# A fifth looked-up group, and one bank of each late step handed from VectorE to ScalarE and GpSimd, in a bilinear-interaction tower

## The chip, the cores and the metric

The kernel runs on one core of one Trainium2 chip. The metric is the device time of one launch in microseconds, the median of several runs. The profile is of one further execution; its span runs from the first to the last instruction.

## The reference

For each of 512 samples, 40 embedding rows of 32 floats are fetched from 40 tables (27 of the tables have 1000 or 1250 rows, the others 12,500 or 125,000). Every pair of fields (i, j), i < j, 780 in all, has its own 32x32 matrix W: the row of field i is multiplied by W and then, by dot product, with the row of field j. The 780 scalars of a sample go through a dense layer to 16 numbers, a layer norm, and a small tower of three layers.

```python
xi = x[:, idx_i, :]; xj = x[:, idx_j, :]          # x: 512 x 40 x 32
t = jnp.einsum('bpe,pef->bpf', xi, W)
p = jnp.einsum('bpf,bpf->bp', t, xj)
h = p @ dense_w + dense_b
out = (h - mu) * rsqrt(var + 0.001) * gamma + beta
h = relu(concat([out, dense_ctx]) @ W_top1 + b_top1)
y = relu(h @ W_top2 + b_top2) @ W_top3
```

## The kernel before

**Groups and steps.** The 40 fields are put in 10 groups of four; a group's embeddings, turned so that 4 x 32 features lie on 128 partitions and the 512 samples on the free axis, are one slice `xT[:, J, :]`. The pairs are taken group against group: 55 steps (J, I) with I <= J, in the order J outer, I inner. `FIRST[J]` is the step (J, 0); FIRST is 0, 1, 3, 6, 10, 15, 21, 28, 36, 45. A step with I = J is called diagonal here: steps 0, 2, 5, 9, 14, 20, 27, 35, 44 and 54.

**One step.** `make_t(s)` (L410, matmuls at L427): TensorE multiplies each of the four 32-row parts of `xT[:, I]` by its weights, each result 128x512 in a PSUM bank of its own. The part q = 0 always goes to the bank `SHARED`; the three others (two in a diagonal step) go to three banks that alternate between even and odd steps (`side(s)`). `multiply(s)` (L311): VectorE multiplies the shared bank by `xT[:, J]` into `prod` (L318, 128x512), then the others in one instruction (L323, 128x1536, or 128x1024 in a diagonal step). `sum_step(s)` (L432, matmuls at L438): TensorE sums `prod` with the dense weights into one accumulating bank. Since fp32 matmuls are issued as two passes, a step is eight passes at L427 and eight at L438 (six and six in a diagonal one).

**Order.** TensorE's order is written out: make_t(s), perhaps a `turn`, then sum_step(s-2), make_t(s+1), and so on. make_t(s) waits until VectorE has multiplied the shared bank of step s-1 (L424), since there is only one such bank; sum_step(s) waits for both products of step s (L436). `prod` has three buffers.

**Where the embeddings come from.** Before, `LOOKED` = 4 groups, the 16 smallest fields, are looked up: `ids_looked` comes by DMA to all partitions (L187), ScalarE makes it fp16 (`halve_ids`, L237), VectorE compares it with row numbers to one-hot planes (`make_hot`, L308, one instruction for each chunk of 128 table rows), ScalarE splits the table's low bytes (`spread_low`, L247), and TensorE multiplies the planes with the table (`look_up`, 4 matmuls at L392 and 8 at L399 a chunk). ScalarE then keeps the two PSUM banks in `xT` (`keep_looked`, L255 and L256). The chunks are 8, 8, 10 and 10. VectorE may be six one-hot planes ahead (`HOTS`). Within the last looked-up group make_t(0) is put before its last five chunks and make_t(1) before its last two. The six other groups are fetched: GpSimd issues 16 indirect DMAs for each (L223, 96 in all, in its own queue), and TensorE turns a fetched group (`turn`, four transposes, L407) behind make_t of the step FIRST[J] - 1, into the bank that this diagonal step leaves free; ScalarE copies it to `xT` (`keep_turned`, L261).

**SyncE's queue.** For each looked-up group its ids (1 MB) and table (640 KB), from the third on after ScalarE is done with the ids two groups before; then the first of six parts of the weights `w_nat` (L194), four DMAs of the dense weights (L198), the identity, the other five parts, and what the tower needs.

**The end.** After sum_step(54) the layer norm and the tower run, about 17 us of short steps on all engines.

Of the kernel before, what the change touches and what calls it, by code (L numbers as in the profile page):

```python
# [9 lines left out]
P = 128  # L10
# [5 lines left out]


SMALL = 1280
LOOKED = 4
FETCHED = G - LOOKED  # L20

BANKS = 7
SHARED = 3
# [9 lines left out]
def build(nc, chunks, ids_looked, ids_fetched, small, tables, rowid_in, w_nat, w_dense, dense_b, gamma, beta, ctx_in,  # L33
# [7 lines left out]
    with ExitStack() as ctx:  # L41
        def sb(name, shape, dt=fp32):
            return ctx.enter_context(nc.sbuf_tensor(name, shape, dt))
# [4 lines left out]
        def sem(name):  # L48
            return ctx.enter_context(nc.semaphore(name))
# [7 lines left out]

        table = sb("table", [P, LOOKED, R, C, E])
        low = sb("low", [P, 2, PLANES, R, C, E], bf16)
        ids_raw = sb("ids_raw", [P, 2, R * B], i32)  # L60
        ids_half = sb("ids_half", [P, 2, R * B], fp16)
        hot = sb("hot", [P, HOTS, R, B], bf16)
# [3 lines left out]

        w1_sb = sb("w1_sb", [P, P])
        w2_sb = sb("w2_sb", [P, L1, N2])
        a1 = sb("a1", [P, L1, B])
        a2 = sb("a2", [P, L2, B])  # L70
        y_sb = sb("y_sb", [P, P])
        hT = sb("hT", [P, B])
# [35 lines left out]
        x_kept = sem("x_kept")  # L108
        t_ready = sem("t_ready")
        prod_ready = sem("prod_ready")  # L110
        summed = sem("summed")
        h_copied = sem("h_copied")
        centred_ready = sem("centred_ready")
# [42 lines left out]
        part_of_row = [next(k for k in range(W_PARTS) if row < rows_of_part(k).stop) for row in range(NBR)]  # L156

        hot_before = [sum(chunks[:k]) for k in range(LOOKED)]
        turn_at = {FIRST[J] - 1: J for J in range(LOOKED, G)}

        CONSTS = 16 * 4
# [8 lines left out]


        def looked_banks(k):
            return [(5, 6), (0, 1), (4, 5), (2, H_BANK)][k]

        def l1_engine(c):
            return "act" if c % 2 == 0 else "dve"
# [39 lines left out]
        @block.gpsimd  # L216
        def _(pool):

            pool.wait_ge(ids_in, 16)
            for k in range(FETCHED):  # L220
                for t in range(BT):
                    for r in range(R):
                        pool.indirect_dma_start(  # L223
                            emb[:, k, t, r * E:(r + 1) * E], None, tables[k * R + r],
                            bass.IndirectOffsetOnAxis(ap=ids_sb[:, k * R + r, t:t + 1], axis=0),
                        ).then_inc(gathered[k], 16)

        @block.scalar
        def _(act):
            def halve_ids(k):  # L230

                act.wait_ge(ids_raw_in[k], 16)
                if k >= 2:

                    act.wait_ge(hot_ready, hot_before[k - 1])
                n = R * B // 2 if k == 0 else R * B
                act.activation(ids_half[:, k % 2, 0:n], ids_raw[:, k % 2, 0:n], ACT.Copy).then_inc(ids_ready, 1)  # L237

            def spread_low(k):

                act.wait_ge(table_in[k], 16)
                if k >= 2:

                    act.wait_ge(hot_used, hot_before[k - 1])
                n = chunks[k]
                for i, scale in ((1, 256.0), (0, 1.0)):
                    act.activation(low[:, k % 2, i, :, 0:n, :], byte(k, i)[:, :, 0:n, :], ACT.Copy,  # L247
                                   scale=scale).then_inc(low_ready, 1)

            def keep_looked(k):  # L250
                words = xT[:, k, :].bitcast(u16).rearrange("p (b two) -> p b two", two=2)
                halves = xT[:, k, :].bitcast(bf16).rearrange("p (b two) -> p b two", two=2)

                act.wait_ge(hot_used, hot_before[k] + chunks[k])
                act.activation(halves[:, :, 1], t_ps[:, looked_banks(k)[0], :], ACT.Copy)  # L255
                act.activation(words[:, :, 0], t_ps[:, looked_banks(k)[1], :], ACT.Copy).then_inc(x_kept, 1)  # L256

            def keep_turned(J):

                act.wait_ge(turned, J - LOOKED + 1)  # L260
                act.activation(xT[:, J, :], t_ps[:, spare(FIRST[J] - 1), :], ACT.Copy).then_inc(x_kept, 1)  # L261

            act.wait_ge(memset_done, 1)
            act.activation(std[:, 0:1], eps[:], ACT.Sqrt)
            halve_ids(0)
            spread_low(0)
            halve_ids(1)
            spread_low(1)
            for k in range(LOOKED):
                if k + 2 < LOOKED:  # L270
                    halve_ids(k + 2)
                    spread_low(k + 2)
                keep_looked(k)
            for J in range(LOOKED, G):
                keep_turned(J)

            act.wait_ge(top_in, TOP)

            act.wait_ge(centred_ready, 1)
            act.activation(sq[:].rearrange("p t d -> p (t d)"), t_ps[:, 6, 0:BT * D], ACT.Square).then_inc(squared, 1)  # L280

            act.wait_ge(var_ready, 1)
            act.activation(std[:], var[:], ACT.Sqrt, bias=eps[:], scale=1.0 / D).then_inc(std_ready, 1)

            act.wait_ge(cat_turned, 1)
            act.activation(catT[:, BH:], t_ps[:, 3, 0:BH], ACT.Identity, bias=bcol[:], scale=gcol[:]).then_inc(catT_act, 1)
            for c in range(0, L1, 2):

                act.wait_ge(l1_ready, c + 1)
                act.activation(a1[:, c, :], t_ps[:, c, :], ACT.Relu, bias=b1_sb[:, c:c + 1]).then_inc(a1_act, 1)  # L290

            act.wait_ge(l2_ready, 1)
            act.activation(a2[:, 0, :], t_ps[:, 4], ACT.Relu, bias=b2_sb[:, 0:1]).then_inc(a2_act, 1)

            act.wait_ge(l2_ready, 3)
            act.activation(a2[:, 1, BH:], t_ps[:, 6, 0:BH], ACT.Relu, bias=b2_sb[:, 1:2]).then_inc(a2_act, 1)

            act.wait_ge(y_ready, 1)
            act.activation(y_sb[:], hT_ps[:, 0:P], ACT.Copy).then_inc(y_kept, 1)

        @block.vector
        def _(dve):
# [8 lines left out]
            def multiply(s):  # L311
                J, I = STEPS[s]

                dve.wait_ge(t_ready, 2 * s + 1)
                if I == 0:

                    dve.wait_ge(x_kept, J + 1)
                dve.tensor_tensor(prod[:, s % PRODS, 0, :], t_ps[:, SHARED, :], xT[:, J, :],  # L318
                                  ALU.mult).then_inc(prod_ready, 1)
                n = len(others(s))  # L320

                dve.wait_ge(t_ready, 2 * s + 2)
                dve.tensor_tensor(prod[:, s % PRODS, 1:1 + n, :], t_ps[:, side(s):side(s) + n, :],  # L323
                                  xT[:, J:J + 1, :].to_broadcast([P, n, B]), ALU.mult).then_inc(prod_ready, 1)
# [54 lines left out]
        def _(pe):  # L379
            def look_up(k, chunk):  # L380
                if chunk == 0:

                    pe.wait_ge(table_in[k], 16)
                    if k == 2:

                        pe.wait_ge(x_kept, 1)
                n = hot_before[k] + chunk
                first, last_one = chunk == 0, chunk == chunks[k] - 1

                pe.wait_ge(hot_ready, n + 1)  # L390
                for r in range(R):
                    pe.matmul(t_ps[r * E:(r + 1) * E, looked_banks(k)[0], :], upper(k)[:, r, chunk, :], hot[:, n % HOTS, r, :],  # L392
                              start=first, stop=last_one)
                for i in (1, 0):
                    if first:

                        pe.wait_ge(low_ready, PLANES * k + 2 - i)
                    for r in range(R):
                        last = pe.matmul(t_ps[r * E:(r + 1) * E, looked_banks(k)[1], :], low[:, k % 2, i, r, chunk, :],  # L399
                                         hot[:, n % HOTS, r, :], start=first and i == 1, stop=last_one and i == 0)  # L400
                last.then_inc(hot_used, 1)
# [8 lines left out]
            def make_t(s):  # L410
                J, I = STEPS[s]
                row = ROWS_OF[J] + I
                if s == 0 or part_of_row[row] != part_of_row[row - 1]:

                    pe.wait_ge(w_in[part_of_row[row]], 16)
                if I == min(J, 1):

                    pe.wait_ge(x_kept, J + 1)
                if s < 2:

                    pe.wait_ge(x_kept, s + 2)
                if s >= 1:

                    pe.wait_ge(prod_ready, 2 * (s - 1) + 1)  # L424
                for q in [0] + others(s):
                    rows = slice(q * E, (q + 1) * E)
                    last = pe.matmul(t_ps[:, bank(s, q), :], w_sb[rows, row, :], xT[rows, I, :], start=True, stop=True)  # L427
                    if q == 0:
                        last.then_inc(t_ready, 1)
                last.then_inc(t_ready, 1)  # L430

            def sum_step(s):  # L432
                J, I = STEPS[s]
                row = ROWS_OF[J] + I

                pe.wait_ge(prod_ready, 2 * s + 2)  # L436
                for q in [0] + others(s):
                    last = pe.matmul(hT_ps[q * E:q * E + D, :], wd_sb[:, row * R + q, :], prod[:, s % PRODS, q, :],  # L438
                                     start=s == (0 if q < R - 1 else 1), stop=s == (NS - 1 if q < R - 1 else NS - 2))
# [139 lines left out]
```

## Time and profile before

| | us |
|---|---|
| median of 3 runs | 178.96 (178.82 to 180.0) |
| the profiled execution, its own time | 179.57 |
| its span | 177.8 |
| TensorE busy | 159.5 (90%) |
| VectorE busy | 150.4 (85%) |
| ScalarE busy | 29.3 (17%) |
| GpSimd busy | 93.4 (53%) |

The span has three stages: the look-up up to about 40 us, the steps up to 160.5 us, and the tower. In rows of the trace, PE is TensorE's matmuls, PEld its weight loads, DVE VectorE, ACT ScalarE, POOL GpSimd and SPq SyncE's queue. A row of the timeline gives the start, the duration, engine, line, operation and the number of instructions merged into it; the bracket says how long the engine was idle before and what released it. TensorE's granted clock is 1.00 in every stretch.

### The profile page before, as it was taken

To read this page: it belongs to the slowest core of one execution; us is meant where nothing else is said; L and a number is where in the kernel's file an instruction comes from. 1 tells how busy PE (TensorE), PEld (TensorE's weight loads), DVE (VectorE), ACT (ScalarE), POOL (GpSimd) and SP (SyncE) were. 2 spreads that over 40 slices of the span, in tenths; PEclk is the share of its full clock that TensorE was granted. 3 is DMA by queue.
4 is the path that set the end of the run, shared out by engine and by line. 5 is a ranking of instruction groups with operands and counts; after the bars stand their busy time and mean duration, and the time that the engine had idled before them with its cause. 6 is when DMAs were issued, how large, how long until landed. Compare 5 with 4: busy or idle time off the path is not lost.

```text
span 177.8 us, 3138 instructions
## 1 busy us (share of the span) xinstructions
PE 159.5 (90%) x1366; PEld 46.8 (26%) x1366; DVE 150.4 (85%) x161; ACT 29.3 (17%) x36; POOL 93.4 (53%) x100
## 2 busy tenths in 40 slices
PE   0189999999999999999999999999999999989794
PEld 0024444322112212212112211221112111116362
DVE  1588999768999998998999899989998999983410
ACT  3397993020001001001001000100001000001411
POOL 0477777777777777777777777777600000000000
PEclk9999999999999999999999999999999999999999
DMA  4999999996211111101010110111000000000000
GB/s 203 337 421 420 388 218 193 354 376 140 26 17 11 18 13 13 15 15 15 11 15 15 14 14 12 15 15 15 11 7 0 0 0 4 0 0 0 0 4 0
DMA packets 9381, 14.86 MB, mean 84 GB/s; under 512 B 5140, under 2 KB 7448, under 8 KB 8728
## 3 DMA queue, kind: packets, MB, share of 16 engines
q1 hardware_dynamic: 6296, 13.08, 22.4%
q0 software_dynamic: 3072, 1.58, 6.1%
q8 instruction: 11, 0.18, 0.4%
q14 instruction: 2, 0.02, 0.0%
HBM read 14.65 MB, written 0.00 MB: 82 GB/s over the span
## 4 chain that ended last, share of the span: by engine, by line
DVE 52%; PE 38%; DMA 3%; ACT 2%; issue 1%; SPq 1%; DVEq 0%; ACTq 0%
DVE prod L323 36%; DVE prod L318 16%; PE t_ps L427 10%; PE t_ps L399 10%; PE t_ps L392 5%; PE t_ps L438 4%; PE t_ps L500 4%; DMA table<-small 3%; PE t_ps L407 2%; ACT low L247 1%; PE t_ps L492 1%; PE t_ps L477 1%; ACT a L290 0%; PE t_ps L483 0%; PE t_ps L470 0%
## 5 line engine op out<-in xcount | busy, mean ns | idle before, releaser
L223 POOL DMA_INDIRECT emb<-tbl,ids_sb x96 | 93.2, 970 | 34.7 <-issue 29.0
L323 DVE TENSOR_TENSOR prod<-t_ps,xT 128x1536 f32<-128x1536 f32 (+1 forms) x55 | 90.8, 1651 | 0.0
L427 PE MATMUL t_ps<-xT,w_sb 32*128 32x512 f32 x420 | 62.7, 639 | 4.2 <-DVE prod L318 0.7
L438 PE MATMUL t_ps<-prod,wd_sb 128*16 128x512 f32 x420 | 57.6, 597 | 0.8 <-DVE prod L323 0.4
L318 DVE TENSOR_TENSOR prod<-t_ps,xT 128x512 f32<-128x512 f32 x55 | 37.6, 683 | 6.0 <-PE t_ps L427 5.8
L427 PEld LDWEIGHTS t_ps<-xT,w_sb 32*128 32x128 f32 x420 | 17.2, 182 | 52.3 <-DVE prod L318 39.1
L308 DVE TENSOR_SCALAR hot<-ids_half,rowid 128x2048 bf16<-128x2048 f16 x36 | 24.9, 758 | 2.0 <-PE t_ps L399 1.4
L399 PE MATMUL t_ps<-hot,low 128*32 128x512 bf16 x288 | 24.0, 407 | 0.8 <-ACT low L247 0.8
L392 PE MATMUL t_ps<-hot,table 128*32 128x512 bf16 x144 | 15.8, 414 | 8.6 <-DMA table<-small 8.3
L261 ACT ACTIVATE xT<-t_ps 128x512 f32<-128x512 f32 x6 | 3.6, 598 | 92.1 <-PE t_ps L407 92.1
L438 PEld LDWEIGHTS t_ps<-prod,wd_sb 128*16 128x16 f32 x420 | 7.2, 94 | 39.1 <-issue 30.2
L399 PEld LDWEIGHTS t_ps<-hot,low 128*32 128x32 bf16 x288 | 8.1, 103 | 10.5 <-issue 2.1
L247 ACT ACTIVATE low<-table 128x1024 bf16<-128x1024 uint8 (+1 forms) x8 | 8.9, 1154 | 2.2 <-DMA table<-small 1.5
L392 PEld LDWEIGHTS t_ps<-hot,table 128*32 128x32 bf16 x144 | 4.2, 102 | 14.6 <-DMA table<-small 8.3
L500 PE MATMUL t_ps<-a,w_sb 128*128 128x256 f32 (+1 forms) x24 | 7.2, 454 | 0.7 <-ACT a L290 0.7
L237 ACT ACTIVATE ids_half<-ids_raw 128x2048 f16<-128x2048 int32 (+1 forms) x4 | 6.8, 1698 | 4.4 <-DMA ids_raw<-ids_looked 4.4
L500 PEld LDWEIGHTS t_ps<-a,w_sb 128*128 128x128 f32 x24 | 4.5, 190 | 3.8 <-issue 1.9
L255 ACT ACTIVATE xT<-t_ps 128x512 bf16<-128x512 f32 x4 | 3.0, 747 | 10.7 <-PE t_ps L399 10.7
L280 ACT ACTIVATE sq<-t_ps 128x64 f32<-128x64 f32 x1 | 0.2, 223 | 26.6 <-PE t_ps L477 26.6
L376 DVE TENSOR_SCALAR a<-t_ps,b_sb 128x256 f32<-128x256 f32 x1 | 0.5, 484 | 4.8 <-PE t_ps L500 4.8
L335 DVE CAST ids_half<-ids_raw 128x1024 f16<-128x1024 int32 x1 | 0.7, 695 | 4.2 <-DMA ids_raw<-ids_looked 4.2
L407 PE MATMUL t_ps<-ident,emb 128*128 128x128 f32 x24 | 3.9, 286 | 0.0
(37 smaller groups left out, 26.0 us busy)
## 6 DMA issues: line engine op xcount, KB each, us to landing
ids_raw<-ids_looked SPq DMA_DIRECT2D x4, 1024.0 KB, 8.1
w_sb<-w_nat SPq DMA_DIRECT2D x5, 576.0 KB, 19.6
table<-small SPq DMA_DIRECT2D x4, 640.0 KB, 9.2
wd_sb<-w_dense SPq DMA_DIRECT2D x4, 440.0 KB
emb<-tbl,ids_sb POOLq DMA_INDIRECT x96, 2.4
w_sb<-w_nat SPq DMA_DIRECT2D x1, 640.0 KB
w_sb<-w SPq DMA_DIRECT2D x1, 512.0 KB
cat<-ctx_in SPq DMA_DIRECT2D x4, 32.0 KB
```

What stands on the lines that cost most here:

```text
L223: pool.indirect_dma_start(emb[:, k, t, r * E:(r + 1) * E], None, tables[k * R + r], bass.IndirectOffsetOnAxis(ap=ids_sb[:, k * R + r, t:t ...
L237: act.activation(ids_half[:, k % 2, 0:n], ids_raw[:, k % 2, 0:n], ACT.Copy).then_inc(ids_ready, 1)
L247: act.activation(low[:, k % 2, i, :, 0:n, :], byte(k, i)[:, :, 0:n, :], ACT.Copy, scale=scale).then_inc(low_ready, 1)
L308: dve.tensor_scalar(hot[:, n % HOTS].rearrange("p r b -> p (r b)"), ids_half[:, k % 2], rowid[:, c:c + 1], None, ALU.is_equal).then_inc(ho ...
L318: dve.tensor_tensor(prod[:, s % PRODS, 0, :], t_ps[:, SHARED, :], xT[:, J, :], ALU.mult).then_inc(prod_ready, 1)
L323: dve.tensor_tensor(prod[:, s % PRODS, 1:1 + n, :], t_ps[:, side(s):side(s) + n, :], xT[:, J:J + 1, :].to_broadcast([P, n, B]), ALU.mult). ...
L392: pe.matmul(t_ps[r * E:(r + 1) * E, looked_banks(k)[0], :], upper(k)[:, r, chunk, :], hot[:, n % HOTS, r, :], start=first, stop=last_one)
L399: last = pe.matmul(t_ps[r * E:(r + 1) * E, looked_banks(k)[1], :], low[:, k % 2, i, r, chunk, :], hot[:, n % HOTS, r, :], start=first and ...
L407: last = pe.transpose(t_ps[:, spare(FIRST[J] - 1), t * P:(t + 1) * P], emb[:, J - LOOKED, t, :], ident[:])
L427: last = pe.matmul(t_ps[:, bank(s, q), :], w_sb[rows, row, :], xT[rows, I, :], start=True, stop=True)
L438: last = pe.matmul(hT_ps[q * E:q * E + D, :], wd_sb[:, row * R + q, :], prod[:, s % PRODS, q, :], start=s == (0 if q < R - 1 else 1), stop ...
L500: last = pe.matmul(dst, w2_sb[:, k, c * P:(c + 1) * P], a1[:, k, cols], start=k == 0, stop=k == L1 - 1)
```

## The change

`LOOKED` becomes 5: a fifth group (four tables of 1250 rows, 10 chunks) is looked up, with its ids, its table, its one-hot planes and ten more calls of `look_up`; 80 indirect DMAs are left of 96, and five turns of six (that behind step 9 goes). The banks of the look-up and the waits on `x_kept` are adapted, and make_t(0) and make_t(1) now stand within the fifth group.

From step `LATE` = 31 on (24 steps) VectorE no longer multiplies the shared bank. ScalarE copies it to one of two SBUF buffers `moved`; GpSimd multiplies `moved` by `xT[:, J]` into `prod`; make_t(s) waits for ScalarE's copy of step s-1 in place of VectorE's product, and for VectorE's other product of step s-2; sum_step(s) waits for VectorE and for GpSimd. The turns for groups 8 and 9 (behind steps 35 and 44) are copied by ScalarE between its copies of the shared bank. `a1` of the tower shares the memory of the one-hot planes.

```diff
-LOOKED = 4
+LOOKED = 5
...
+        moved = sb("moved", [P, 2, B])
...
-        a1 = sb("a1", [P, L1, B])
+        a1 = hot[:, 0:2].rearrange("p h r b -> p (h r b)").bitcast(fp32).rearrange("p (c b) -> p c b", b=B)
...
+        LATE = FIRST[7] + 3
+        def early_units(s):
+            return 2 * min(s, LATE) + max(s - LATE, 0)
...
-            return [(5, 6), (0, 1), (4, 5), (2, H_BANK)][k]
+            return [(5, 6), (0, 1), (4, 5), (0, 1), (2, H_BANK)][k]
...
+            for s in range(LATE, NS):
+                J, I = STEPS[s]
+                pool.wait_ge(moved_ready, s - LATE + 1)
+                pool.tensor_tensor(prod[:, s % PRODS, 0, :], moved[:, (s - LATE) % 2, :], xT[:, J, :],
+                                   ALU.mult).then_inc(prod_pool, 1)
...
             for J in range(LOOKED, G):
-                keep_turned(J)
+                if FIRST[J] - 1 < LATE:
+                    keep_turned(J)
+            for s in range(LATE, NS):
+                act.wait_ge(t_ready, 2 * s + 1)
+                if s - LATE >= 2:
+                    act.wait_ge(prod_pool, s - LATE - 1)
+                act.activation(moved[:, (s - LATE) % 2, :], t_ps[:, SHARED, :], ACT.Copy).then_inc(moved_ready, 1)
+                if s in turn_at:
+                    keep_turned(turn_at[s])
...
-                dve.tensor_tensor(prod[:, s % PRODS, 0, :], t_ps[:, SHARED, :], xT[:, J, :],
-                                  ALU.mult).then_inc(prod_ready, 1)
+                if s < LATE:
+                    dve.tensor_tensor(prod[:, s % PRODS, 0, :], t_ps[:, SHARED, :], xT[:, J, :],
+                                      ALU.mult).then_inc(prod_ready, 1)
...
-                    if k == 2:
-                        pe.wait_ge(x_kept, 1)
+                    if k in (2, 3):
+                        pe.wait_ge(x_kept, k - 1)
...
-                    pe.wait_ge(x_kept, s + 2)
-                if s >= 1:
+                    pe.wait_ge(x_kept, 4)
+                if 1 <= s <= LATE:
                     pe.wait_ge(prod_ready, 2 * (s - 1) + 1)
+                if s > LATE:
+                    pe.wait_ge(moved_ready, s - LATE)
+                    pe.wait_ge(prod_ready, early_units(s - 1))
...
-                pe.wait_ge(prod_ready, 2 * s + 2)
+                pe.wait_ge(prod_ready, early_units(s + 1))
+                if s >= LATE:
+                    pe.wait_ge(prod_pool, s - LATE + 1)
```

## Rows read from the trace of the kernel before

**Rows 1.** The chain that ended last, by line, share of the span.

```profile
DVE prod L323 36%; DVE prod L318 16%; PE t_ps L427 10%; PE t_ps L399 10%; PE t_ps L392 5%; PE t_ps L438 4%; PE t_ps L500 4%; DMA table<-small 3%; PE t_ps L407 2%; ACT low L247 1%; PE t_ps L492 1%; PE t_ps L477 1%; ACT a L290 0%; PE t_ps L483 0%; PE t_ps L470 0%
```

**Rows 2.** Look-up; steps 31-53: length, busy us (x count) per engine, clock, DMA, GB/s.

```profile
16.30:31.00 14.70, 14.70 (x277) 7.03 (x270) 14.70 (x24) 10.98 (x12) 11.35 (x12) 1.00 1.03 284
...
105.58:157.64 52.06, 49.68 (x373) 10.99 (x366) 51.16 (x47) 1.19 (x2) 17.21 (x19) 1.00 0.05 7
```

**Rows 3.** The timeline of VectorE, steps 28 and 29.

```profile
98.78 0.69 DVE L318 TENSOR_TENSOR prod<-t_ps,xT 128x512 f32<-128x512 f32 x1 [0.54 <-PE t_ps L427]
99.39 1.75 DVE L323 TENSOR_TENSOR prod<-t_ps,xT 128x1536 f32<-128x1536 f32 x1
101.06 0.68 DVE L318 TENSOR_TENSOR prod<-t_ps,xT 128x512 f32<-128x512 f32 x1
```

**Rows 4.** The timeline of TensorE, turn 7 to make_t(29), and make_t(31).

```profile
96.06 0.65 PE L407 MATMUL t_ps<-ident,emb 128*128 128x128 f32 x4
96.64 1.05 PE L438 MATMUL t_ps<-prod,wd_sb 128*16 128x512 f32 x8
97.62 1.14 PE L427 MATMUL t_ps<-xT,w_sb 32*128 32x512 f32 x8
98.69 1.05 PE L438 MATMUL t_ps<-prod,wd_sb 128*16 128x512 f32 x8
99.68 1.14 PE L427 MATMUL t_ps<-xT,w_sb 32*128 32x512 f32 x8
...
104.05 1.14 PE L427 MATMUL t_ps<-xT,w_sb 32*128 32x512 f32 x8
```

**Rows 5.** The timeline of the look-up, TensorE and VectorE.

```profile
14.82 17.52 DVE L308 TENSOR_SCALAR hot<-ids_half,rowid 128x2048 bf16<-128x2048 f16 x26 [0.32 <-PE t_ps L399]
...
16.30 0.60 PE L399 MATMUL t_ps<-hot,low 128*32 128x512 bf16 x8
...
30.55 0.60 PE L399 MATMUL t_ps<-hot,low 128*32 128x512 bf16 x8
...
31.66 0.40 PE L392 MATMUL t_ps<-hot,table 128*32 128x512 bf16 x3 [0.30 <-issue]
```

**Rows 6.** The timeline of ScalarE: ids converted, table spread, the last keep.

```profile
14.98 1.93 ACT L237 ACTIVATE ids_half<-ids_raw 128x2048 f16<-128x2048 int32 x1 [0.49 <-DMA ids_raw<-ids_looked]
...
22.99 2.43 ACT L247 ACTIVATE low<-table 128x1280 bf16<-128x1280 uint8 x2
...
38.79 0.74 ACT L255 ACTIVATE xT<-t_ps 128x512 bf16<-128x512 f32 x1 [8.15 <-PE t_ps L399]
```

**Rows 7.** Line 194: SyncE's DMAs of the weights: ns min/median/max, first and last start us.

```profile
L194 SPq DMA_DIRECT2D w_sb<-w_nat x6: 432/434/468, 13.5 to 18.3; - x6
```

**Rows 8.** The timeline of VectorE around diagonal steps 5 and 9.

```profile
46.88 0.68 DVE L318 TENSOR_TENSOR prod<-t_ps,xT 128x512 f32<-128x512 f32 x1
...
48.78 0.69 DVE L318 TENSOR_TENSOR prod<-t_ps,xT 128x512 f32<-128x512 f32 x1
...
55.57 0.68 DVE L318 TENSOR_TENSOR prod<-t_ps,xT 128x512 f32<-128x512 f32 x1
...
57.93 0.69 DVE L318 TENSOR_TENSOR prod<-t_ps,xT 128x512 f32<-128x512 f32 x1 [0.54 <-PE t_ps L427]
```

**Rows 9.** The timeline at the last step, TensorE.

```profile
159.51 1.04 PE L438 MATMUL t_ps<-prod,wd_sb 128*16 128x512 f32 x6 [0.42 <-DVE prod L323]
```

**Rows 10.** Groups by line and form: busy us, mean ns, idle before.

```profile
L261 ACT ACTIVATE xT<-t_ps 128x512 f32<-128x512 f32 x6 | 3.6, 598 | 92.1 <-PE t_ps L407 92.1
```

**Rows 11.** GpSimd: three gathers of the timeline, and the first 80 by line 223.

```profile
6.15 1.22 POOL L223 DMA_INDIRECT emb<-tbl,ids_sb  x1 [5.71 <-DMA ids_sb<-ids_fetched]
...
20.20 1.02 POOL L223 DMA_INDIRECT emb<-tbl,ids_sb  x1 [0.30 <-issue]
...
98.62 0.94 POOL L223 DMA_INDIRECT emb<-tbl,ids_sb  x1 [0.30 <-issue]
...
L223 POOL DMA_INDIRECT emb<-tbl,ids_sb x80: 940/944/1404, 6.2 to 107.4; - x80
```

More of the change, by code:

```diff
@@ L110, in build @@
         prod_ready = sem("prod_ready")
+        prod_pool = sem("prod_pool")
+        moved_ready = sem("moved_ready")
         summed = sem("summed")
```

## The prediction

> **What bounds the kernel now.** I read the chain first, then the busy time of two stretches, then the timelines inside them. In the chain [rows 1] VectorE's two products hold 52% of the span, TensorE's look-up (L399, L392) 15%. The stretches tell the two stages apart [rows 2]: in the look-up TensorE is busy for all of 14.70 us; in steps 31 to 53 VectorE is busy 51.16 of 52.06 us, TensorE 49.68. So VectorE bounds the steps, but TensorE stands close behind, and that is what the reader has to take from these rows: whatever is taken from VectorE, the steps can only fall to TensorE's own pace.
>
> VectorE's pace is 52.06/23 = 2.26 us a step. Of it the large product takes 101.06 - 99.39 = 1.67 [rows 3], the shared one the other 0.59. TensorE's pace can be read where it runs without a wait, behind a turn [rows 4]: sum_step 97.62 - 96.64 = 0.98, make_t 98.69 - 97.62 = 1.07, together 2.05 us; the next two starts (98.69, 99.68) repeat it. A turn costs 96.64 - 96.06 = 0.58.
>
> **The fifth group, on the path.** Between 16.30 and 30.55 lie 22 chunks: 14.25/22 = 0.648 us each, TensorE without a gap [rows 2, 5]. Ten more chunks are 10 x 0.648 = 6.48 us in front of the steps. Each of its other costs needs a cover:
> - VectorE makes ten more planes at 17.52/26 = 0.674 [rows 5]. That is 0.026 slower than TensorE, so it loses 0.26 us of a lead of up to six planes (about 3.9 us): nothing. Without that lead it would cost just these 0.26.
> - ScalarE converts the fifth ids (1.93 us) and spreads the table (2.43 us). It idles 8.15 us before the keep at 38.79 [rows 6], just ahead of the point where the new chunks want both: nothing. The keep of the fifth group stands at the end as that of the fourth did.
> - SyncE issues two more DMAs (1.66 MB) ahead of the weights, the first once ScalarE has converted the third ids, at 14.98 + 1.93 = 16.9 us [rows 6]. With two issues of some 0.4 the weights then start near 17.7 in place of 13.5 [rows 7], 4.2 later, and all that is queued behind them as well. But all their users, make_t and sum_step, come 6.48 later, and the chain has no wait for a weight now [rows 1]: what was in time stays in time, by 2.3 us more. Nothing; the uncovered price would be at most the 4.2.
> - TensorE gets 240 more instructions. The look-up shows one gap of 0.30 that the profile puts to issue [rows 5]; another may come: 0 to 0.30, I take 0.15.
>
> The gathers: the 80th starts at 107.4 [rows 11]. While the look-up lasts a gather takes 1.02 us in place of 0.94, with 0.30 between, so 6.48 us more of look-up delay the rest by about five times 0.08. GpSimd is free near 107.4 + 0.4 + 0.94 = 108.7. The first copied bank reaches it near 112 (below). Nothing waits there; with 96 it would have been another 20 us.
>
> **The turn that goes.** From the diagonal step 9 with turn 4 to step 10 it is 57.93 - 55.57 = 2.36, from the diagonal step 5 without one 48.78 - 46.88 = 1.90 [rows 8]. Saved: 0.46. Steps 2 to 30 otherwise keep VectorE's pace.
>
> **Steps 31 to 54.** make_t(31) starts at 104.05 [rows 4], in the changed kernel near 104.05 + 6.48 + 0.15 - 0.46 = 110.2. VectorE's share falls to 1.67 a step, below TensorE's 2.05, so TensorE is late next. Inside a step at make_t's start t: the results are there at t + 1.16 (97.62 [rows 4], and VectorE, which waits for them, starts at 98.78 [rows 3]), ScalarE's copy takes 0.60 by the nearest row, the same copy of another bank [rows 10], so the shared bank is free at t + 1.16 + 0.60 + 0.05 = t + 1.81, before make_t wants it at t + 2.05. By the slower row (0.74 [rows 6]) it is 1.95: still nothing. What would stand behind a late copy is all of TensorE's queue, sum_step included. GpSimd then has from t + 1.86 to sum_step(s) at t + 2 x 2.05 + 1.07 = t + 5.17, and must keep one product a step.
>
> GpSimd's product has no row. Bounds: below 0.68, VectorE's for the same shape, above 1.75, VectorE's for three times the shape [rows 3]; GpSimd's own instruction nearest to it, a gather, takes 0.94 [rows 11], and I take that. All three are below 2.05 a step, and below the 3.3 us of slack. Only the last step is tighter: sum_step(54) can start at t + 1.07 + 2 x 0.98 = t + 3.03, GpSimd is done at t + 1.86 + product: above 1.17 it costs, at 1.75 it is 0.58. A gain is excluded, as TensorE is the limit. By the Trainium skill, GPSIMD Engine Reference, section 3.1, an fp32 product of 2048 columns takes 4497 ns on GpSimd, by estimate 1.12 us for 512; by that, too, the sum stays as it is.
>
> Sum of this stage: before, make_t(31) to sum_step(54) took 159.51 - 104.05 = 55.46 [rows 4, 9]. Now 23 x 2.05 + two turns 2 x 0.58 + 1.07 + 2 x 0.98 = 51.34. Saved: 4.12.
>
> **Sum.** 6.48 + 0.15 - 0.46 - 4.12 = +2.05. The profiled execution took 179.57, so 181.62 by it; it stood 0.61 above the median of the runs, and against 178.96 the forecast is 181.0.
>
> **Rivals.**
> - *TensorE's pace is not yet its floor* (not slower). If make_t ran at sum_step's 0.98, a step would be 1.96, 24 x 0.09 = 2.2 us less: 178.8. It decides from 1.96 down; at VectorE's 1.67 a step 24 x 0.38 = 9.1 less, 171.9. For it: only stretches near a turn show the pace. Against it: the pairs 0.98 and 1.07 recur without idle time of PE, and make_t loads 128 columns of weights a pass against 16.
> - *GpSimd and VectorE shut each other out.* Then a step is 1.67 plus GpSimd's product: with 0.68 it is 2.35, 24 x 0.30 = 7.2 more, 188.2; with 1.75 it is 3.42, 24 x 1.37 = 32.9 more, 213.9. It decides from a product of 0.38. For it: a gather takes 1.02 beside the one-hot compares and 0.94 beside the products [rows 11], so the two engines do touch. Against it: the 1.67 of [rows 3] was taken while gathers ran at 0.94, and the mean of 2.26 over a stretch in which they fill 17.21 of 52.06 us [rows 2] is that of 1.67 plus 0.59. The Trainium skill, SBUF - State Buffer, section Who interferes with whom, says that VectorE and GpSimd exclude each other only where VectorE runs a two-port mode or reads two SBUF inputs; the large product reads one of its inputs from PSUM. By that rule the rival has no ground, and the two gather times agree with it.
> - *GpSimd's first product comes late.* sum_step(31) stands still by what exceeds 3.31 minus the product, 1.56 to 2.63 us, and TensorE can't win it back. GpSimd's first gather took 1.22 against 1.02, so 0.2 [rows 11]: no loss; a start of 4 us would give 181.0 + 1.4 to 2.4, about 183. The Trainium skill, GPSIMD Engine Reference, section 2.1, puts near 6 us on the first call of a freshly loaded kernel; by that figure the time would be about 184.8. No run here shows one.
>
> **How the numbers follow.** Forecast 72%, its own range 180.4 to 182.2 (terms without the gap 180.86, with the gap and the slow product 181.74, and 0.5 either way for runs). Faster floor 12%, exclusion 8%, late first product 8%. A measurement here tells about 1% from no change, 1.8 us, so the bounds are 177.2 and 180.75. The forecast's lower part lies within: 28 of its 72; of the faster floor 7 of 12 are beyond 177.2. So faster 0.07, same 0.28 + 0.05 = 0.33, slower 0.44 + 0.08 + 0.08 = 0.60. The range 178.8 to 182.4 holds the forecast, the mild half of the faster floor and a mild late start, about 80%.
>
> **What would show it.** Right: the look-up longer by 6.5 us at 0.65 a chunk; L427 starts in the late steps 2.05 apart with PE idle only at the turns or not at all; VectorE idle about 0.4 a step there, waiting for L427; GpSimd's product below 1.8; L323 still 1.67 to 1.75. Wrong: PE idle in late steps behind ScalarE or GpSimd, L323 longer than 1.75, a late pace off 2.05, or a look-up that grows by other than 6.5.

## The result and the profile after

The changed kernel takes 180.48 us (median of 16 runs, 180.02 to 181.55), the kernel before in the same runs 179.24: ratio 1.0089, interval 1.0068 to 1.0111. By that interval it is slower by 1.2 to 2.0 us (the two medians are 1.24 us apart); the forecast was 2.05 us slower. By the bound of 1% it counts as no change, the second likeliest of the three (0.33), though the interval is clear of 1. The profiled execution took 181.55 in place of 179.57, 1.98 more.

The chain that ended last, page of the changed kernel; it answers to [rows 1]:

```profile
PE 62%; DVE 26%; DMA 3%; ACT 3%; issue 2%; POOLq 1%; POOL 1%; SPq 1%; DVEq 0%; ACTq 0%
PE t_ps L459 21%; DVE prod L350 17%; PE t_ps L473 15%; PE t_ps L426 12%; DVE prod L345 9%; PE t_ps L419 6%; PE t_ps L535 4%; DMA table<-small 3%; PE t_ps L434 2%; ACT low L263 1%; POOLq L41 1%; POOL prod L241 1%; PE t_ps L527 1%; PE t_ps L512 1%; ACT hot L316 0%
```

The lines have moved: L459 and L473 are make_t and sum_step, L345 and L350 VectorE's shared and large product, L426 and L419 the look-up, L434 the turn, L299 ScalarE's copy, L241 GpSimd's product. VectorE's share of the chain has halved, from 52 to 26%, and TensorE's has taken its place. Busy time of the look-up and of the late steps, as in [rows 2] (length; PE, PEld, DVE, ACT, POOL, each with its count; granted clock, DMA share, GB/s):

```profile
16.28:37.00 20.72, 20.72 (x388) 9.71 (x384) 20.72 (x33) 16.71 (x17) 15.84 (x17) 1.00 1.02 305
112.00:158.00 46.00, 46.00 (x352) 10.47 (x352) 37.49 (x23) 14.34 (x24) 27.66 (x22) 1.00 0.00 1
```

TensorE is busy for all of 46.00 us of the late steps (before: 49.68 of 52.06), VectorE for 37.49. TensorE's timeline in the late steps, as in [rows 4]:

```profile
124.80 1.14 PE L459 MATMUL t_ps<-xT,w_sb 32*128 32x512 f32 x8
125.87 1.05 PE L473 MATMUL t_ps<-prod,wd_sb 128*16 128x512 f32 x8
126.85 1.14 PE L459 MATMUL t_ps<-xT,w_sb 32*128 32x512 f32 x8
```

126.85 - 124.80 = 2.05, split into 1.07 and 0.98. The three other engines in those steps: one row of VectorE's timeline, then the groups of GpSimd and ScalarE (busy us, mean ns, idle before):

```profile
126.10 1.76 DVE L350 TENSOR_TENSOR prod<-t_ps,xT 128x1536 f32<-128x1536 f32 x1 [0.29 <-PE t_ps L459]
...
L241 POOL TENSOR_TENSOR prod<-moved,xT 128x512 f32<-128x512 f32 x24 | 30.5, 1271 | 22.9 <-ACT moved L299 22.9
...
L299 ACT ACTIVATE moved<-t_ps 128x512 f32<-128x512 f32 x24 | 14.3, 597 | 41.3 <-PE t_ps L459 41.3
```

VectorE's large product takes 1.76 us, where it took 1.75 [rows 3], ScalarE's copy the 0.60 of [rows 10], GpSimd's product 1.27 us. Each of the three waits for an engine ahead of it, and TensorE's matmuls wait for none of them, save once, at the last step. Timeline of make_t(31) and of the last step:

```profile
109.85 1.14 PE L459 MATMUL t_ps<-xT,w_sb 32*128 32x512 f32 x8
...
158.22 1.13 PE L459 MATMUL t_ps<-xT,w_sb 32*128 32x512 f32 x6
...
160.06 1.28 POOL L241 TENSOR_TENSOR prod<-moved,xT 128x512 f32<-128x512 f32 x1 [0.79 <-ACT moved L299]
...
161.48 1.05 PE L473 MATMUL t_ps<-prod,wd_sb 128*16 128x512 f32 x6 [0.28 <-POOL prod L241]
```

The last sum waits 0.28 us for GpSimd. Before, it started at 159.51 [rows 9], so here 1.97 later.

All experiments are read by the same three stages, from the timeline of VectorE: the start of the large product of step 3, the time from there to that of step 30, and from there to the first instruction of the layer norm.

```
                              step 3   3 to 30   30 to norm
before                         42.96     60.96     56.77
changed                        49.24     60.48     52.93
five groups, no late part      49.20     60.49     56.78
four groups, steps 42-54       41.73     60.96     54.66
changed, last on VectorE       49.27     60.50     52.71
changed, every second step     48.16     60.50     52.72
changed, half large product    48.64     60.48     52.93
changed, two products          48.19     60.48     63.40
changed, one among gathers     47.81     60.50     52.93
changed, two SBUF inputs       49.10     60.49     68.07
four groups, steps 42-53       42.41     60.95     54.46
  and 24, 31 among gathers     42.29     60.80     53.88
  each one gather earlier      43.45     60.38     53.88
five groups, products early    48.50     57.66     53.58
```

From step 3 on, kernels with the same steps agree within 0.02 us. The first column does not: the look-up takes up to 1.7 us more or less from one execution to the next, so single times can't tell small differences apart, but the last two columns can. One row needs care: with five groups and products early, GpSimd has the shared bank of step 30, so VectorE starts the large product of that step about 0.6 us sooner. That moves 0.6 us from the second column to the third, and only the sum of the two, 111.24, can be compared (changed: 113.41).

### The profile page after: what moved, and what is told of

Read it like the earlier page. It is cut to its first block, busy times and chain, and to the rows that moved or that the text cites. A ratio compares the mean times of both kernels' runs of the same rounds, so it can differ in the third digit from the quotient of the medians.

```text
span 179.7 us, 3487 instructions
## 1 busy us (share of the span) xinstructions
PE 163.9 (91%) x1482; PEld 49.1 (27%) x1482; DVE 144.5 (80%) x147; ACT 48.7 (27%) x64; POOL 108.6 (60%) x108
## 4 chain that ended last, share of the span: by engine, by line
PE 62%; DVE 26%; DMA 3%; ACT 3%; issue 2%; POOLq 1%; POOL 1%; SPq 1%; DVEq 0%; ACTq 0%
PE t_ps L459 21%; DVE prod L350 17%; PE t_ps L473 15%; PE t_ps L426 12%; DVE prod L345 9%; PE t_ps L419 6%; PE t_ps L535 4%; DMA table<-small 3%; PE t_ps L434 2%; ACT low L263 1%; POOLq L41 1%; POOL prod L241 1%; PE t_ps L527 1%; PE t_ps L512 1%; ACT hot L316 0%
## 5 line engine op out<-in xcount | busy, mean ns | idle before, releaser
L350 DVE TENSOR_TENSOR prod<-t_ps,xT 128x1536 f32<-128x1536 f32 (+1 forms) x55 | 90.9, 1653 | 8.8 <-PE t_ps L459 8.7
L233 POOL DMA_INDIRECT emb<-tbl,ids_sb x80 | 77.9, 974 | 29.5 <-issue 24.1
L459 PE MATMUL t_ps<-xT,w_sb 32*128 32x512 f32 x420 | 62.7, 639 | 1.9 <-DVE prod L345 0.7
L473 PE MATMUL t_ps<-prod,wd_sb 128*16 128x512 f32 x420 | 57.6, 597 | 0.7 <-issue 0.4
L241 POOL TENSOR_TENSOR prod<-moved,xT 128x512 f32<-128x512 f32 x24 | 30.5, 1271 | 22.9 <-ACT moved L299 22.9
L334 DVE TENSOR_SCALAR hot<-ids_half,rowid 128x2048 bf16<-128x2048 f16 x46 | 31.4, 752 | 2.0 <-PE t_ps L426 1.5
L426 PE MATMUL t_ps<-hot,low 128*32 128x512 bf16 x368 | 30.0, 400 | 1.1 <-ACT low L263 0.8
L459 PEld LDWEIGHTS t_ps<-xT,w_sb 32*128 32x128 f32 x420 | 17.2, 182 | 48.7 <-DVE prod L345 19.3
L419 PE MATMUL t_ps<-hot,table 128*32 128x512 bf16 x184 | 18.9, 401 | 8.3 <-DVE hot L334 8.3
L299 ACT ACTIVATE moved<-t_ps 128x512 f32<-128x512 f32 x24 | 14.3, 597 | 41.3 <-PE t_ps L459 41.3
L345 DVE TENSOR_TENSOR prod<-t_ps,xT 128x512 f32<-128x512 f32 x31 | 21.1, 682 | 4.6 <-PE t_ps L459 4.3
L473 PEld LDWEIGHTS t_ps<-prod,wd_sb 128*16 128x16 f32 x420 | 7.3, 94 | 39.5 <-DVE prod L350 19.9
L426 PEld LDWEIGHTS t_ps<-hot,low 128*32 128x32 bf16 x368 | 9.9, 101 | 13.7 <-issue 2.7
L263 ACT ACTIVATE low<-table 128x1280 bf16<-128x1280 uint8 (+1 forms) x10 | 11.3, 1182 | 2.9 <-DMA table<-small 1.8
L419 PEld LDWEIGHTS t_ps<-hot,table 128*32 128x32 bf16 x184 | 4.9, 101 | 15.0 <-DMA table<-small 8.3
L535 PE MATMUL t_ps<-hot,w_sb 128*128 128x256 f32 (+1 forms) x24 | 7.2, 455 | 0.7 <-ACT hot L316 0.7
L535 PEld LDWEIGHTS t_ps<-hot,w_sb 128*128 128x128 f32 x24 | 4.5, 190 | 3.8 <-issue 1.9
```

Source lines behind the costliest of these rows:

```text
L233: pool.indirect_dma_start(emb[:, k, t, r * E:(r + 1) * E], None, tables[k * R + r], bass.IndirectOffsetOnAxis(ap=ids_sb[:, k * R + r, t:t ...
L241: pool.tensor_tensor(prod[:, s % PRODS, 0, :], moved[:, (s - LATE) % 2, :], xT[:, J, :], ALU.mult).then_inc(prod_pool, 1)
L299: act.activation(moved[:, (s - LATE) % 2, :], t_ps[:, SHARED, :], ACT.Copy).then_inc(moved_ready, 1)
L334: dve.tensor_scalar(hot[:, n % HOTS].rearrange("p r b -> p (r b)"), ids_half[:, k % 2], rowid[:, c:c + 1], None, ALU.is_equal).then_inc(ho ...
L535: last = pe.matmul(dst, w2_sb[:, k, c * P:(c + 1) * P], a1[:, k, cols], start=k == 0, stop=k == L1 - 1)
```

## The experiments

**The two halves apart.** First the fifth group without the late part, as a diff to the changed kernel:

```diff
-        LATE = FIRST[7] + 3
+        LATE = NS
```

> Five groups looked up, but VectorE multiplies every bank to the end (no copy by ScalarE, no product on GpSimd). Theory: the two halves of the change add up, and the fifth group by itself is a plain loss: +6.3 us for ten chunks, -0.5 for the turn that goes, so 5.8 us above before, ratio 1.032. Rival 1, the fifth group costs the steps nothing because what it adds lies beside the DMA of the weights: ratio 1.00. Rival 2, part of the loss seen in the changed kernel comes from the late steps, and the fifth group alone costs under 4 us: ratio under 1.022.

Measured: 185.46 against 179.18, ratio 1.034 (1.0276 to 1.0403). The steps are those of before (56.78) less the turn (60.49 in place of 60.96), and step 3 starts 6.24 us later. The ratios of both rivals, 1.00 and under 1.022, lie outside the interval. Then the late part without the fifth group:

```diff
-LOOKED = 5
+LOOKED = 4
...
-        LATE = FIRST[7] + 3
+        LATE = FIRST[8] + 6
```

with the banks and waits of the look-up as before.

> Four groups looked up as before; ScalarE copies and GpSimd multiplies the shared bank only from step 42 on (13 steps), which is when the 96 gathers have been issued. Theory: TensorE's pace of 2.05 us holds from there: make_t(42) to sum_step(54) takes 12 x 2.05 + 0.58 + 3.03 + 0.28 = 28.5 us in place of 30.6, so 2.1 us below before, ratio 0.988; the gathers end near 128.3 and the first copy is there near 130.7, so nothing waits. Rival 1, GpSimd's change from gathers to products takes longer than the 3.8 us that were free in the changed kernel's trace: sum_step(42) waits, ratio about 1.00. Rival 2, the late gain needs the fifth group (GpSimd free early) to be worth anything: ratio 1.00 or above.

Measured: 177.38 against 179.18, ratio 0.991 (0.9875 to 0.9946). The last stage is 56.77 - 54.66 = 2.11 us shorter, as expected; the ratio is a little nearer to 1, with the expected 0.988 inside its interval and the 1.00 of both rivals outside. GpSimd came straight from its 96 gathers (timeline of that kernel):

```profile
126.35 0.94 POOL L233 DMA_INDIRECT emb<-tbl,ids_sb  x1 [0.30 <-issue]
129.57 1.26 POOL L241 TENSOR_TENSOR prod<-moved,xT 128x512 f32<-128x512 f32 x1 [2.27 <-ACT moved L299]
```

It waited 2.27 us for the first copy, not the copy for it. So the loss is the fifth group's, the late part is a gain by itself, and it does not need the fifth group. By the table the group costs 6.24 - 0.47 = 5.77 us and buys eleven more late steps, 54.66 - 52.93 = 1.7 us.

**Is 2.05 TensorE's own pace?** Two runs of the changed kernel with less work beside TensorE. In one VectorE multiplies half the columns in late steps and leaves the others out:

```diff
-                dve.tensor_tensor(prod[:, s % PRODS, 1:1 + n, :], t_ps[:, side(s):side(s) + n, :],
-                                  xT[:, J:J + 1, :].to_broadcast([P, n, B]), ALU.mult).then_inc(prod_ready, 1)
+                w = BH if s >= LATE else B
+                dve.tensor_tensor(prod[:, s % PRODS, 1:1 + n, 0:w], t_ps[:, side(s):side(s) + n, 0:w],
+                                  xT[:, J:J + 1, 0:w].to_broadcast([P, n, w]), ALU.mult).then_inc(prod_ready, 1)
```

> As the changed kernel, but from step 31 on VectorE multiplies only 256 of the 512 columns of the other banks (the other half of those products is left out, so the sums take old values there). Theory: TensorE bounds the late steps, 2.05 us each; VectorE at 0.9 in place of 1.67 us changes nothing: time within 0.4 us of the changed kernel, late pace 2.05, and GpSimd's product stays at 1.27 us. Rival 1, VectorE or the memory that it and GpSimd share still sets the pace: late pace below 2.0, 24 x 0.1 = 2 us less or more. Rival 2, GpSimd's product is held up by VectorE: it falls below 1.2 us.

In the other only every second late step is handed over:

```diff
-        LATE = FIRST[7] + 3
+        OFF = list(range(FIRST[7] + 3, NS, 2))
```

with all waits counted over the steps of OFF.

> As the changed kernel, but from step 31 on only every second step (31, 33, ... 53) goes to ScalarE and GpSimd. Theory: the late pace is TensorE's own. VectorE then needs (2.26 + 1.67)/2 = 1.97 us a step on the mean, still below 2.05, so half the work moved gives the whole gain: late pace 2.05, time within 0.5 us of the changed kernel, ratio to before 1.007 to 1.010. Rival, each moved product is worth its own share of the gain (24 products, 3.9 us): half of it is lost, 2 us above the changed kernel, ratio about 1.020.

Busy time from 112 to 156 us, first the run with half the large product, then that with every second step:

```profile
112.00:156.00 44.00, 44.00 (x339) 10.12 (x336) 19.57 (x21) 13.74 (x23) 26.35 (x22) 1.00 0.00 1
```

```profile
112.00:156.00 44.00, 44.00 (x336) 10.06 (x336) 41.02 (x33) 7.17 (x12) 12.71 (x10) 1.00 0.00 1
```

TensorE is busy throughout in both. With VectorE's work halved the last stage stays at 52.93 (time 180.79, ratio 1.0075, 1.004 to 1.0109), and GpSimd's product at 1.267 us: the pace is not VectorE's, and VectorE does not hold GpSimd up. With half the steps handed over, that is with half of ScalarE's copies and of GpSimd's products, it is 52.72, no more than with all, so the pace is not theirs either. (The last step is VectorE's in this run; with all others handed over it is 52.71, below.) The ratio, 1.0121 at 180.86 us, is a little above the 1.007 to 1.010 expected; its interval, 1.0069 to 1.0174, contains the changed kernel's 1.0089 and not the rival's 1.020. So the gain is not a share for each product: what counts is that VectorE falls below TensorE on the mean.

**The last step.**

```diff
-        LATE = FIRST[7] + 3
+        OFF = list(range(FIRST[7] + 3, NS - 1))
```

> As the changed kernel, but step 54, the last, is multiplied by VectorE alone. Theory: GpSimd's product of 1.27 us is 0.1 us above what the last step hides, with the wait for it 0.28 us of idle TensorE before the last sum; with VectorE the last sum starts 0.2 to 0.3 us earlier, and the time is 0.3 us below the changed kernel, ratio to before 1.007. Rival: VectorE's two products in the last step end as late as GpSimd's, no change, TensorE again idle 0.2 to 0.3 us there.

Measured: the last stage 52.71, 0.22 us less, and no wait before the last sum. The time, 180.59 (ratio 1.007, 1.0037 to 1.0103), cannot show so little.

**Does GpSimd bound the pace once it is asked for more?**

```diff
+                if s > LATE:
+                    pool.wait_ge(spent_done, s - LATE)
+                pool.tensor_tensor(spent[:], moved[:, (s - LATE) % 2, :], xT[:, J, :], ALU.mult).then_inc(spent_done, 1)
                 pool.tensor_tensor(prod[:, s % PRODS, 0, :], moved[:, (s - LATE) % 2, :], xT[:, J, :],
                                    ALU.mult).then_inc(prod_pool, 1)
```

> As the changed kernel, but GpSimd makes each late product twice (the first into a buffer that nobody reads). Theory: GpSimd hides one product of 1.27 us below TensorE's 2.05 and has 0.7 us left, so two do not fit: the pace becomes GpSimd's, two products and two waits, about 2.6 to 2.7 us a step, 24 x 0.6 = 13 to 16 us above the changed kernel, TensorE idle behind GpSimd. Rival, the slack of three buffers hides it and the time stays within 2 us.

Timeline of that kernel:

```profile
125.64 1.05 PE L478 MATMUL t_ps<-prod,wd_sb 128*16 128x512 f32 x8 [0.35 <-POOL prod L246]
126.62 1.14 PE L464 MATMUL t_ps<-xT,w_sb 32*128 32x512 f32 x8
126.69 1.28 POOL L246 TENSOR_TENSOR prod<-moved,xT 128x512 f32<-128x512 f32 x1
127.91 1.30 POOL L245 TENSOR_TENSOR spent<-moved,xT 128x512 f32<-128x512 f32 x1
...
129.09 1.14 PE L464 MATMUL t_ps<-xT,w_sb 32*128 32x512 f32 x8
```

The pace is 129.09 - 126.62 = 2.47, that is two products at 1.23 each: back to back they lie closer than their own 1.28 to 1.30. TensorE waits 0.35 a step. The last stage is 10.5 us longer, the right kind and below the 13 to 16 expected, which counted each product with a gap; the time of the one run is 191.39. One product leaves 2.05 - 1.27 = 0.78 us free, which is the idle time that the trace shows before L241 in the late steps.

**Do the two engines shut each other out, and when?** VectorE's large product with both inputs in SBUF:

```diff
-                dve.tensor_tensor(prod[:, s % PRODS, 1:1 + n, :], t_ps[:, side(s):side(s) + n, :],
+                t_in = xT[:, 0:n, :] if s >= LATE else t_ps[:, side(s):side(s) + n, :]
+                dve.tensor_tensor(prod[:, s % PRODS, 1:1 + n, :], t_in,
```

> As the changed kernel, but from step 31 on VectorE's large product reads both inputs from SBUF (the embeddings in place of the PSUM banks, so the dot products of those steps are left out). It asks under what condition VectorE and GpSimd shut each other out. Theory, with the Trainium skill, SBUF - State Buffer, section Who interferes with whom: with two SBUF inputs they exclude each other, VectorE's 1.67 and GpSimd's 1.27 add to about 2.9 us a step, 24 x 0.9 = 20 us above the changed kernel, and both kinds of row grow. Rival: nothing of the kind, pace 2.05 and both durations as in the changed kernel.

Groups of that kernel, then its timeline of TensorE:

```profile
L241 POOL TENSOR_TENSOR prod<-moved,xT 128x512 f32<-128x512 f32 x24 | 63.9, 2700 | 3.5 <-ACT moved L299 3.5
L351 DVE TENSOR_TENSOR prod<-xT 128x1536 f32<-128x1536 f32 x21 | 56.6, 2756 | 0.1
```

```profile
126.32 1.14 PE L460 MATMUL t_ps<-xT,w_sb 32*128 32x512 f32 x8 [0.57 <-DVE prod L351]
...
129.06 1.14 PE L460 MATMUL t_ps<-xT,w_sb 32*128 32x512 f32 x8 [0.56 <-DVE prod L351]
```

GpSimd's rows grow from 1.27 to 2.70 and VectorE's from 1.75 to 2.76 us, the pace to 129.06 - 126.32 = 2.74, the time of the one run to 196.89. Is VectorE's two-input product perhaps that slow by itself? The first of them answers it, as it started 0.3 us ahead of GpSimd's first (durations in ns, lowest, median and highest, then the start):

```profile
L351 DVE TENSOR_TENSOR prod<-xT x1: 1745/1745/1745, 111.3 to 111.3; 128x1536 f32<-128x1536 f32 x1
...
L241 POOL TENSOR_TENSOR prod<-moved,xT x1: 2572/2572/2572, 111.6 to 111.6; 128x512 f32<-128x512 f32 x1
```

VectorE's took 1.745 us, no longer than with an input from PSUM, and it was GpSimd's that was held up, to 2.57. So the engines do shut each other out, but of the products run here only in this form, and the rule of the Trainium skill (SBUF - State Buffer, Who interferes with whom) agrees with both runs; 2.74 is 0.2 below the sum of 1.67 and 1.27. A version that copied the other banks, too, to SBUF would meet it.

**What does GpSimd pay for changing over?**

```diff
+                if k == FETCHED - 2:
+                    pool_product(20)
+            for s in OFF[1:]:
+                pool_product(s)
```

> As the changed kernel, but GpSimd also makes the product of step 20, between its 64th gather and the 16 last. It shows what the change of GpSimd from gathers to a product and back costs, which the 3.8 us of waiting hid in the changed kernel. Theory: the change over is short, under 1 us each way, since the first product of the changed kernel started 0.08 us after its copy; the gathers then go on about 1.5 to 3 us later and the time is within 0.5 us of the changed kernel. Rival, by the Trainium skill's figure near 6 us for the first call of freshly loaded code: 6 us on each side, sum_step(20) waits for about 4 us, and TensorE can make up nothing in the steps of VectorE's pace, so 3 to 5 us above the changed kernel.

Timeline of GpSimd in that kernel:

```profile
86.64 0.94 POOL L243 DMA_INDIRECT emb<-tbl,ids_sb  x1 [0.30 <-issue]
87.68 1.29 POOL L236 TENSOR_TENSOR prod<-moved,xT 128x512 f32<-128x512 f32 x1
89.13 0.98 POOL L243 DMA_INDIRECT emb<-tbl,ids_sb  x1 [0.16 <-issue]
```

The product starts 0.10 us after the gather and the next gather 0.16 after the product: 89.13 - 87.68 = 1.45 us from start to start. As two gathers lie 0.30 apart without it, the gathers behind the product come only about 1.25 us later. The time, 180.13 in one run, and the stages are the changed kernel's. The 6 us that the Trainium skill (GPSIMD Engine Reference, section 2.1) gives for the first call of freshly loaded code do not arise here, on either side, though this is GpSimd's first product in that kernel; no run shows whether its code had to be loaded.

**A version that beats both.** The runs point to four groups, with products on GpSimd where its gathers leave room. First the two gains already seen, as a diff to the changed kernel, with the banks and waits of the look-up as before:

```diff
-LOOKED = 5
+LOOKED = 4
...
-        LATE = FIRST[7] + 3
+        OFF = list(range(FIRST[8] + 6, NS - 1))
```

> Four groups, the shared bank copied and multiplied by GpSimd in steps 42 to 53, the last step by VectorE. Theory: the 2.11 us that steps 30 to 54 lost in the run with four groups and steps 42 to 54, and 0.22 more for the last step: 2.3 us below before, ratio 0.987. Rival: the last step gives nothing beside four groups, ratio 0.988 to 0.992.

Measured: 176.88 against 179.23, ratio 0.9878 (0.9821 to 0.9935), last stage 54.46, 2.31 less than before. The rival's 0.988 to 0.992 lies in the interval, too; against it stands the last stage, 0.20 shorter than with the last step on GpSimd (54.66). Then two products among the gathers:

```diff
-        OFF = list(range(FIRST[8] + 6, NS - 1))
+        OFF = [24, 31] + list(range(FIRST[8] + 6, NS - 1))
+        BETWEEN = {67: [24], 78: [31]}
```

> As the run before it, and GpSimd also makes the products of steps 24 and 31 between its gathers (behind the 67th and the 78th). Theory: a product among the gathers costs GpSimd only 1.45 us, and each lets two steps run at TensorE's 2.05 in place of 2.26: 2 x 0.43 = 0.9 us (0.6 of them before make_t(31) or just behind it), so 3.2 to 3.5 us below before, ratio 0.981. Rival: the gathers that come 1.45 us later for each product reach turn 8 or 9 too late, TensorE waits there, and the time is as with products in the late steps alone, ratio 0.987 or above.

Measured: 175.95, ratio 0.9845 (0.9806 to 0.9884), an interval that holds the 0.981 expected and the rival's 0.987 alike, so the stages have to decide. The last stage lost its 0.58 (54.46 to 53.88), but steps 3 to 30 only 0.15. Here is why (timeline of TensorE):

```profile
93.18 1.05 PE L481 MATMUL t_ps<-prod,wd_sb 128*16 128x512 f32 x8 [0.50 <-POOL prod L238]
```

sum_step(24) waited 0.50 us for GpSimd, since one gather too many stood ahead of the product. At the turns, where the rival put the loss, TensorE waits for no gather. With both products one gather earlier (`BETWEEN = {66: [24], 77: [31]}`):

> As the run with two products among the gathers, each now one gather earlier (behind the 66th and the 77th). In that run sum_step(24) waited 0.50 us for GpSimd, whose product started 2.5 us after the copy was there. Theory: the product now starts 1.25 us earlier, the wait of 0.50 us goes, and steps 3 to 30 take about 60.4 us in place of 60.8: 0.4 to 0.5 us less, ratio to before 0.981 to 0.983. Rival: the wait for GpSimd hid a bound by VectorE, and nothing changes: 60.8 us, ratio 0.9845.

Measured: steps 3 to 30 take 60.38, the wait is gone; 176.59 against 179.55, ratio 0.9829 (0.9802 to 0.9855). This is the best of the kernels by ratio, 1.7% below before and 2.6% below the changed one. Its interval and that of the run before it overlap, and so the rival's 0.9845 is not excluded by time; the stages tell them apart (60.38 against 60.80).

**What could the fifth group give at best?** Products in 16 steps from 4 to 39 among the gathers, and in steps 43 to 53:

> Five groups, and GpSimd makes a product in 16 steps from step 4 to 39, between its gathers, and in steps 43 to 53. It asks what the fifth group could give at best, with the steps at TensorE's pace nearly throughout. Theory: 27 steps of 2.05 in place of 2.26 in steps 3 to 30 save 3 to 3.5 us more than the changed kernel's late steps, so 1 us below before, ratio 0.994: the ten chunks (6.3 us) still eat most of it, and four groups stay ahead by 1 to 2.5 us. Rival: free of the bound by VectorE throughout, five groups beat four: ratio 0.98 or less.

Measured: 178.76 against 179.23, ratio 0.9983 (0.9956 to 1.0009). From step 3 to the layer norm it takes 57.66 + 53.58 = 111.24 us, 2.2 less than the changed kernel (the 2.8 by which the second column falls hold 0.6 that the third loses, as said at the table), and TensorE is busy 56.19 us of the 57.00 from 48 to 105. That is nearly TensorE's floor for five groups, and it only breaks even with before, 0.8 us short of the expected 0.994 (the steps gave 2.2 where 3 to 3.5 were expected). The rival falls: four groups stay ahead, by 1.5% of the time. Four groups with as many products among the gathers were not run.

## Why the prediction was right

The bound was named rightly: in the late steps VectorE gave way to TensorE at 2.05 us, the very number read behind a turn before. The runs with half the large product and with every second step show that neither VectorE nor ScalarE and GpSimd set this pace, so the rival of a faster floor falls; the run with two SBUF inputs shows what the rival of exclusion would have looked like, and the products among gathers that a late first product has no ground.

Term by term, by the profiled executions:
- *The fifth group, 6.48 + 0.15.* VectorE's large product of step 3 came 49.24 - 42.96 = 6.28 later. The ten chunks cost what was said: the sixth chunk, from which on a chunk takes 0.65 us, started 0.19 earlier than before (timeline of TensorE, before and changed), and 6.28 + 0.19 = 6.47.

```profile
15.44 0.39 PE L392 MATMUL t_ps<-hot,table 128*32 128x512 bf16 x4
...
15.25 0.38 PE L419 MATMUL t_ps<-hot,table 128*32 128x512 bf16 x4
```

  The 0.15 for another gap of issue was wrong: both executions have one gap of 0.30 near the end of the look-up, and in the other runs it was there or not with four groups and with five alike. Over all kernels above, five with four groups and nine with five, step 3 starts at 42.6 and 48.7 on the mean, 6.1 apart. None of the covers failed: from 12 us to step 3 no matmul waits for a weight, a plane, the converted ids or the table; the weights' DMA started at 17.9 (said: 17.7).
- *The turn that goes, -0.46.* Measured 60.96 - 60.48 = 0.48.
- *Steps 31 to 54, -4.12.* Measured 56.77 - 52.93 = 3.84; in the prediction's own terms make_t(31) to sum_step(54) took 161.48 - 109.85 = 51.63 in place of 51.34. What was off is the last step. Its make_t starts at t = 158.22, GpSimd's product at t + 1.84 (said: 1.86, with 0.05 for a hand-over that no row gave; from ScalarE to GpSimd it took 0.08), and the sum at t + 3.26 in place of t + 3.03: 0.23 of the missing 0.28. Two sizes make it up. The value taken for GpSimd's product was 0.94, after a gather; it takes 1.27, above the 1.17 at which the last step starts to pay, which is 0.10 by the prediction's own sum. And the way from the product to the sum was put at nothing: the product ends at 160.06 + 1.28 = 161.34, and the sum starts 0.14 later. The estimate from the Trainium skill (GPSIMD Engine Reference, section 3.1, whose figure is for an addition), 1.12, was nearer and still on the wrong side. With the last step on VectorE 0.22 of it come back.
- *GpSimd free in time.* Its last gather ended at 106.93 + 0.95 = 107.88 (said: 108.7, as the look-up was to delay the gathers; they came 0.5 earlier than before, and nothing hung on it), its first product waited for its copy till 111.69 (said: near 112).
- *The sum.* +6.28 - 0.48 - 3.84 = +1.96 against +2.05. The fifth group cost 0.35 less and the late steps saved 0.28 less than said, and that the two cancel to 0.1 is luck. The profiled times differ by 1.98; the ratio over all runs gives 1.2 to 2.0.

Where the forecast stood a little off is the class: 0.60 was put on slower by over 1%, and it is slower by 0.9%. With the forecast 0.26 us above that bound and a look-up that varies by 1.7 us between executions, 0.60 against 0.33 was too sure.

## What to carry to other kernels

Before work is taken from the engine that bounds a stage, read the pace of the next one in a stretch where it runs without a wait: 2.26 against 2.05 us capped the gain at 0.21 a step, whoever takes the work and however much. Then half the work is worth as much as all of it, so it should be taken where it is free. And a part added only to make room for another (here ten chunks, 5.8 us, so that GpSimd is free eleven steps sooner, 1.7 us) needs its own sum, and a run of its own.

## What the runs showed of the hardware

- GpSimd went from indirect DMAs to a tensor product and back within 0.10 and 0.16 us; its product of 128x512 fp32 takes 1.27 us, and 1.23 back to back, against 0.68 on VectorE, which reads one input from PSUM.
- VectorE's and GpSimd's products beside each other cost next to nothing while VectorE reads one input from PSUM (1.76 against 1.75 us for VectorE's), and 2.70 and 2.76 us each when it reads both from SBUF; the first such product of VectorE, begun ahead of GpSimd's, took its 1.745 us, and GpSimd's waited.
- The look-up of one and the same shape took 41.7 to 43.5 us up to step 3 with four groups and 47.8 to 49.3 with five. Most of the difference arises at its start: the first chunks take 1.28 us each and the others 0.65, with TensorE's granted clock at 1.00 in both stretches, and over all kernels the 21st chunk starts between 24.0 and 25.5 us. Near the end some executions show a gap of issue (0.14 to 0.49 us) and others none. Why the first chunks take longer, and what makes up the rest, was not followed.
